# A graph attention layer and a top-2 expert layer on one core: score columns split earlier, idle TensorE products, x turned second half first, and rings of twelve tiles

## The chip, the core and the metric

The kernel runs on one core of a Trainium2 chip. TensorE multiplies matrices from SBUF into PSUM, VectorE and ScalarE work element by element, GpSimd does the same and issues the indirect DMAs, and SyncE issues the plain DMAs. Each engine takes its instructions in the order in which they are written and waits on semaphores for the others. The metric is the device time of one execution in microseconds (us).

## The reference

The input x has 64 graphs of 128 nodes with 128 features, and adj is a 0/1 matrix for each graph. Two layers follow, each added to its input.

```python
def gnn(h, adj, W, a):                       # h = layernorm(x)
    Wh = h @ W
    s1, s2 = Wh @ a[:128, 0], Wh @ a[128:, 0]
    e = leaky_relu(s1[:, :, None] + s2[:, None, :], 0.2)
    attn = softmax(where(adj > 0, e, -9e15), axis=2)
    return attn @ Wh
def ffn(xf, ...):                            # xf = layernorm(x), 8192 rows
    probs = softmax(xf @ gate_w + gate_b)    # 8 experts
    keep each row's two largest probs as weights cw
    return sum over e of cw[:, e] * (gelu(xf @ W1[e] + b1[e]) @ W2[e] + b2[e])
x = x + gnn(layernorm(x), adj, W, a)
x = x + ffn(layernorm(x), gate_w, gate_b, W1, b1, W2, b2)
```

## The kernel before, in words

**First half: the graph layer and the router.** The graphs are worked in 8 groups of 8 (GB = 8, NG = 8). For a group g, TensorE turns the eight 128x128 blocks of x (`turn_x`, into the PSUM tile `q_ps`, 1024 columns wide, in two halves of four blocks), ScalarE copies each half out (`copy_xT`), TensorE multiplies by the extended weights (`project`, into `wh_ps`), and ScalarE copies the product out with its normalisation (`copy_wh`, ten instructions; the last raises `wh_ready`). Two columns of this product are s1 and s2. VectorE splits them into a rounded part and a rest (`split_s`, two instructions into `s_cols`), TensorE transposes them into 32 rows of `q_ps`, ScalarE copies these rows out (`copy_s`, into `s_rows`), and TensorE builds the masked scores in both halves of `q_ps` (`score`: two products for the mask, one with `s_rows` moving, four with `s_rows` as weights, for each half). ScalarE copies the scores out, VectorE does the leaky step and the row maxima for both halves (`softmax_shift`, four instructions), and ScalarE takes the exponentials (`exp`). `attend` transposes the probabilities through `q_ps` (`copy_probsT` on ScalarE) and multiplies them with Wh into `at_ps`. VectorE reads that (`row_sums`, line 626, and `x1`, line 634), forms the new x, the layer norm and the router of the group before.

This is a software pipeline written out by hand. In turn i of the loop VectorE does `rows_and_first(i)`, then `softmax_shift(i + 1)`, then `split_s(i + 2)`, then the norms and the rest of the router of group i - 1. TensorE does `score(i + 1)`, `attend(i)`, `count_ranks(i - 2)`, `turn_x(i + 3)`, `project(i + 3)`. ScalarE does `copy_s(i + 1)`, `exp(i)`, both copies of scores, both of `probsT`, `copy_wh(i + 2)`, `copy_rank(i - 2)`, both copies of xT and the mask of group i + 2. `count_ranks` and `copy_rank` give each row its place in a table sorted by its pair of experts; VectorE turns the ranks into positions (`slots`, line 826), and GpSimd scatters each graph's rows to DRAM (`sort_rows`, line 338: eight indirect DMAs for a group, one after the other).

**Second half: the experts.** The sorted rows are read back as 91 tiles of 128 rows that share a pair of experts. For tile n SyncE loads `xt` (line 288; it first waits, on line 287, until the store of the tile that had the same slot has landed), ScalarE normalises (line 554), TensorE transposes (line 1340) and multiplies by W1 (line 1350), ScalarE applies gelu (line 545), TensorE multiplies by W2 (lines 1369 and 1371), VectorE combines, and GpSimd stores the tile by an indirect DMA (line 345). `xt` and the output tile `o_sb` are rings of XR = 8 slots.

At the start of the kernel TensorE runs 14 products of ones (`keep_busy`, line 1205) whose result nobody reads.

Of the kernel before, what the change touches and what calls it, by code (L numbers as in the profile page):

```python
# [5 lines left out]
F32 = mybir.dt.float32  # L6
# [7 lines left out]
P = 128  # L14
# [13 lines left out]
W2C = B1 + HC  # L28
B2C = W2C + HC * P
WCOLS = B2C + P  # L30
XR = 8
WR = 3
NO_TOKEN = 1 << 20
HALF_MASK = -(2.0 ** 52)
# [7 lines left out]
def build(nc, x, adj, W, a, gate_w, gate_b, W1, b1, W2, b2, out, sorted_rows):  # L42
# [7 lines left out]
    with ExitStack() as ctx:  # L50
# [172 lines left out]
        PL = 3  # L223
        OS = 2

        def bank(ps, g):
            return ps[:, g // 3, :], g % 3

# [157 lines left out]
        def _(act):  # L386
# [5 lines left out]
                    .then_inc(mask_ready, 1)  # L392

            def copy_xT(g, h):
                act.wait_ge(xT_done, 2 * g + h + 1)
                if g >= 1:
                    act.wait_ge(wh_done, g)
                nc.scalar.activation(xT[:, 4 * h:4 * h + 4, :].rearrange("d g n -> d (g n)"), q_ps[:, h * 512:(h + 1) * 512],  # L398
                                     ACT.Copy).then_inc(xT_ready, 1)
# [20 lines left out]
            def copy_s(g):  # L420
                act.wait_ge(s_done, g + 1)
                if g >= 1:
                    act.wait_ge(scores_done, 2 * g)
                nc.scalar.activation(s_rows[:, :], q_ps[0:32, 0:P], ACT.Copy).then_inc(s_ready, 1)

            def copy_scores(g, h):
                act.wait_ge(scores_done, 2 * g + h + 1)
# [68 lines left out]
            for i in range(NG):  # L496
                if i + 1 < NG:
                    copy_s(i + 1)
                exp(i)
                if i + 1 < NG:  # L500
                    copy_scores(i + 1, 0)
                    copy_scores(i + 1, 1)
                copy_probsT(i, 0)
                copy_probsT(i, 1)
                if i >= 1:
                    rough_rstd(i - 1)
                if i + 2 < NG:
                    copy_wh(i + 2)
                if i >= 2:
                    copy_rank(i - 2)  # L510
                if i + 3 < NG:
                    copy_xT(i + 3, 0)
                    copy_xT(i + 3, 1)
                if i >= 1:
                    exp_router(i - 1)
                if i + 2 < NG:
                    make_mask(i + 2)
# [53 lines left out]
        def _(dve):  # L571
# [467 lines left out]
            for i in range(NG):  # L1039
                if i == 0:  # L1040
                    for b in range(3):
                        row_sums(0, b)
                        for k in range(3 * b, min(3 * b + 3, GB)):
                            x1(0, k)
                    gates(0)
                else:
                    rows_and_first(i)
                if i + 1 < NG:
                    softmax_shift(i + 1)
                if i + 2 < NG:  # L1050
                    split_s(i + 2)
                if i == 0:
                    for k in range(GB):
                        of_x1(0, k)
                    for k in range(GB):
                        of_x(0, k)
                    norms(0)
                elif i < NG - 1:
                    norms_and_second(i)
                else:  # L1060
                    last_norms_and_second()
# [140 lines left out]
        def _(pe):  # L1202
            def keep_busy(count):
                for _ in range(count):
                    nc.tensor.matmul(q_ps[:, 0:512], ones_bf[:, 0:P], ones_bf[:, :], start=True, stop=True)

            pe.wait_ge(filled, 1)
            keep_busy(10)
            pe.wait_ge(centre_ready, 1)
# [8 lines left out]

            def turn_x(g):
                pe.wait_ge(x_loaded[g % XB], 16 * (g // XB) + 16)  # L1220
                for h in range(2):
                    if g == 1:
                        pe.wait_ge(xT_ready, 1 + h)
                    elif g == 2:
# [9 lines left out]
            def project(g):  # L1234
                if g >= 1:
                    pe.wait_ge(wh_ready, g)
                else:
                    pe.wait_ge(setup_act, 3)
                for k in range(GB):
                    if k % 4 == 0:  # L1240
                        pe.wait_ge(xT_ready, 2 * g + 1 + k // 4)
                    dst, o = bank(wh_ps, k)
                    last = nc.tensor.matmul(dst[:, o * WE:(o + 1) * WE], xT[:, k, :], w_ext[:, :], start=True, stop=True)  # L1243
                last.then_inc(wh_done, 1)

            def score(g):
# [5 lines left out]
                else:  # L1252
                    pe.wait_ge(probsT_ready, 2 * (g - 1))
                    pe.wait_ge(rank_ready, g - 3)
                nc.tensor.transpose(q_ps[0:32, 0:P], s_cols[:, :, :, :].bitcast(F32).rearrange("n h w g -> n (h w g)"),
                                    ident[:, :]).then_inc(s_done, 1)
                pe.wait_ge(s_ready, g + 1)
                pe.wait_ge(mask_ready, g + 1)
                for h in range(2):
                    cols = slice(h * 512, (h + 1) * 512)  # L1260
                    nc.tensor.matmul(q_ps[:, cols], mask_rows[:, :], ones_bf[0:32, :], start=True, stop=False)
                    nc.tensor.matmul(q_ps[:, cols], mask_diag[:, :], mask[:, g % 2, cols], start=False, stop=False)
                    nc.tensor.matmul(q_ps[:, cols], s_rows[:, :],  # L1263
                                     selector[:, h * 4:(h + 1) * 4, :].rearrange("k g m -> k (g m)"), start=False, stop=False)
                    for k in range(h * 4, (h + 1) * 4):
# [42 lines left out]
            turn_x(2)  # L1308
            project(2)
            for i in range(NG):  # L1310
                if i + 1 < NG:
                    score(i + 1)
                attend(i)
                if i >= 2:
                    count_ranks(i - 2)
# [13 lines left out]

            count_ranks(NG - 2)  # L1330
            turn_table(0)
            count_ranks(NG - 1)

            experts_bf = experts[:, :, :].bitcast(BF16)
# [80 lines left out]
```

## Time and profile before

| | |
|---|---|
| median of 3 runs | 407.04 us (406.85 to 407.87) |
| the profiled execution's own time | 406.91 us |
| its span, first to last instruction | 405.1 us |
| mean granted TensorE clock, as a share of full speed | 0.877 |
| busy share: TensorE products, VectorE, ScalarE, GpSimd | 79%, 60%, 61%, 44% |
| start of the first step of the loop, of the expert tiles' first transpose, of the last one's | 36.78, 181.27, 387.64 us |

The times in the profile count from the first instruction of the span. A wait is put down to the engine whose signal came last; "remote" says that the profile found no releaser, and "issue" that the engine waited for nothing that the profile shows. The granted clock is 1.00 at 2.4 GHz and 0.50 at 1.2 GHz. Starts of products are recorded, their ends are modelled.

### The profile page before, as it was taken

The numbers are of one execution on the slowest core, as the hardware profiler recorded it, in microseconds if no ns is written. First come the engines' busy times: TensorE is split into PE (matmuls) and PEld (weight loads), VectorE is DVE, ScalarE is ACT, GpSimd is POOL, SyncE is SP. The second block draws the span as 40 slices with busy tenths as digits, with TensorE's granted clock in tenths as the row PEclk, the third lists the DMA queues.
The fourth block names the chain that finished last, engine by engine and source line by source line (L and its number), as shares of the span: only waits on it lengthen the run. The fifth ranks groups of instructions, "written<-read, shape, count | busy, mean of one in ns | idle before, by whom it ended". The sixth has DMA issues, their size and how long they took to land.

```text
span 405.1 us, 9364 instructions
## 1 busy us (share of the span) xinstructions
PE 321.8 (79%) x2356; PEld 288.2 (71%) x2356; DVE 243.3 (60%) x1056; ACT 248.0 (61%) x796; POOL 178.9 (44%) x203
## 2 busy tenths in 40 slices
PE   6888979955863841338769999999999999999980
PEld 3667647743741641218668999999999999999970
DVE  4656596983849397673446656555655556556640
ACT  3665665734654240136447887778877787888840
POOL 5848000546061535673643444444434444444440
PEclk9977677888895668658989999999999999999996
DMA  7962130409710101131222221222222211122100
GB/s 202 298 186 63 43 104 8 125 29 203 93 54 8 47 22 41 47 89 41 61 56 59 55 68 47 55 57 56 69 60 62 68 40 52 51 54 67 35 0 0
DMA packets 42231, 28.07 MB, mean 69 GB/s; under 512 B 5188, under 2 KB 40030, under 8 KB 42182
## 3 DMA queue, kind: packets, MB, share of 16 engines
q1 hardware_dynamic: 37222, 18.69, 19.7%
q0 software_dynamic: 4960, 8.80, 7.1%
q8 instruction: 22, 0.36, 0.4%
q14 instruction: 27, 0.22, 0.2%
HBM read 16.78 MB, written 12.23 MB: 72 GB/s over the span
## 4 chain that ended last, share of the span: by engine, by line
PE 58%; DVE 18%; another core or an unknown queue 6%; issue 5%; ACT 5%; POOL 3%; DMA 2%; POOLq 0%; SPq 0%; DVEq 0%; ACTq 0%
PE at_ps L1371 21%; PE wh_ps L1350 19%; PE at_ps L1283 3%; PE at_ps L1369 3%; DVE rows L634 3%; PE q_ps L1340 2%; PE q_ps L1275 2%; DVE lrelu L607 2%; PE wh_ps L1243 2%; ACT hid L545 2%; DVE bn L654 2%; PE q_ps L1266 1%; DVE less_max L612 1%; PE q_ps L1263 1%
## 5 line engine op out<-in xcount | busy, mean ns | idle before, releaser
L345 POOL DMA_INDIRECT out_x<-o_sb,xt x91 | 89.6, 984 | 114.3 <-DVE o_sb L1170 105.9
L545 ACT ACTIVATE hid<-wh_ps,pair_w 128x128 f32<-128x128 f32 x364 | 103.9, 370 | 23.2 <-PE wh_ps L1350 22.7
L1371 PE MATMUL at_ps<-experts,hid 128*128 x728 | 112.3, 289 | 0.0
L338 POOL DMA_INDIRECT sorted_rows<-rows,pos x64 | 62.6, 979 | 90.6 <-DVE pos L835 73.2
L1350 PE MATMUL wh_ps<-xnT,pair_w 128*128 128x128 f32 x728 | 99.4, 280 | 3.9 <-DVE pair_w L843 3.8
L1371 PEld LDWEIGHTS at_ps<-experts,hid 128*128 128x128 f32 x728 | 96.7, 193 | 2.5
L1350 PEld LDWEIGHTS wh_ps<-xnT,pair_w 128*128 128x128 f32 x728 | 90.5, 196 | 5.0 <-DVE pair_w L843 4.3
L843 DVE COPY pair_w<-experts 128x258 f32 x182 | 54.4, 299 | 27.7 <-issue 18.5
L1167 DVE SCALAR_TENSOR_TENSOR o_sb<-at_ps,xt 128x128 f32<-128x128 f32 x91 | 31.9, 350 | 62.2 <-PE at_ps L1371 57.1
L554 ACT ACTIVATE xn<-xt 128x128 f32<-128x128 f32 x91 | 44.4, 489 | 12.6 <-DMA xt<-sorted_rows 7.3
L1369 PE MATMUL at_ps<-experts,ones_bf 65*128 x182 | 41.0, 225 | 5.6 <-ACT hid L545 5.5
L1170 DVE SCALAR_TENSOR_TENSOR o_sb<-at_ps,xt,o_sb 128x128 f32<-128x128 f32 x91 | 31.9, 351 | 3.2
L535 ACT ACTIVATE xnT<-q_ps 128x128 f32<-128x128 f32 x91 | 25.4, 279 | 12.6 <-PE q_ps L1340 4.7
L1283 PE MATMUL at_ps<-wh,probsT 128*128 128x139 f32 x128 | 27.4, 394 | 1.8 <-ACT probsT L448 1.8
L1283 PEld LDWEIGHTS at_ps<-wh,probsT 128*128 128x128 f32 x128 | 26.0, 293 | 3.6 <-issue 3.2
L1340 PE MATMUL q_ps<-ident,xn 128*128 128x128 f32 x91 | 25.4, 281 | 1.7 <-ACT xn L554 1.7
L626 DVE RECIPROCAL rowinv<-at_ps 128x3 f32<-128x3 f32 (+1 forms) x24 | 4.1, 170 | 35.4 <-PE at_ps L1283 27.4
L468 ACT ACTIVATE rank<-q_ps 128x252 f32<-128x252 f32 x8 | 3.0, 381 | 36.2 <-PE q_ps L1298 21.2
L1369 PEld LDWEIGHTS at_ps<-experts,ones_bf 65*128 65x128 bf16 x182 | 18.1, 99 | 7.8 <-issue 7.6
L1243 PE MATMUL wh_ps<-w_ext,xT 128*128 128x146 f32 x128 | 20.5, 320 | 3.4 <-ACT xT L398 3.4
L1243 PEld LDWEIGHTS wh_ps<-w_ext,xT 128*128 128x128 f32 x128 | 19.0, 216 | 5.2 <-issue 3.6
L1275 PE MATMUL q_ps<-ident,probs 128*128 128x128 f32 x64 | 14.7, 390 | 9.4 <-ACT probs L439 6.9
(198 smaller groups left out, 417.3 us busy)
## 6 DMA issues: line engine op xcount, KB each, us to landing
xt<-sorted_rows SPq DMA_DIRECT2D x91, 66.5 KB
xin<-in_x SPq DMA_DIRECT2D x8, 512.0 KB, 4.7
adj_sb<-in_adj SPq DMA_DIRECT2D x8, 512.0 KB
sorted_rows<-no_row SPq DMA_DIRECT2D x1, 1862.0 KB, 20.0
out_x<-o_sb,xt POOLq DMA_INDIRECT x91
experts<-in_L_ffn_W SPq DMA_DIRECT2D x1, 1024.0 KB, 8.9
experts<-in_L_ffn_W SPq DMA_DIRECT2D x2, 512.0 KB, 8.9
sorted_rows<-rows,pos POOLq DMA_INDIRECT x64
```

Source lines behind the costliest of these rows:

```text
L338: nc.gpsimd.indirect_dma_start(out=sorted_rows, out_offset=bass.IndirectOffsetOnAxis(ap=pos[:, t:t + 1], axis=0), in_=rows[:, t, :], in_of ...
L345: nc.gpsimd.indirect_dma_start(out=out_v, out_offset=bass.IndirectOffsetOnAxis(ap=xt[:, n % XR, TOK:TOK + 1].bitcast(I32), axis=0), in_=o_ ...
L545: last = nc.scalar.activation(hid[:, n % WR, q, :], wh_ps[:, n % WR, q * P:(q + 1) * P], ACT.Gelu, bias=pair_w[:, n % WR, k, B1 + c:B1 + c ...
L554: nc.scalar.activation(xn[:, n % 2, :], t[:, 0:P], ACT.Identity, bias=t[:, SHIFT:SHIFT + 1], scale=t[:, RSTD:RSTD + 1]).then_inc(xn_ready, 1)
L843: last = nc.vector.tensor_copy(pair_w[:, n % WR, k, :], experts[:, bass.ds(e, 1), 0:W2C])
L1167: nc.vector.scalar_tensor_tensor(out=o_sb[:, n % XR, :], in0=at_ps[:, n % 2, 0:P], scalar=t[:, CWA:CWA + 1], in1=t[:, 0:P], op0=ALU.mult, ...
L1243: last = nc.tensor.matmul(dst[:, o * WE:(o + 1) * WE], xT[:, k, :], w_ext[:, :], start=True, stop=True)
L1283: last = nc.tensor.matmul(dst[:, o * (WK + 1):(o + 1) * (WK + 1)], probsT[:, k, :], wh[:, g % WB, k, :], start=True, stop=True)
L1340: nc.tensor.transpose(q_ps[:, (n % 2) * 512:(n % 2) * 512 + P], xn[:, n % 2, :], ident[:, :]).then_inc(xnT_done, 1)
L1350: last = nc.tensor.matmul(wh_ps[:, n % WR, q * P:(q + 1) * P], pair_w[:, n % WR, k, c * P:(c + 1) * P], xnT[:, n % 2, :], start=True, stop ...
L1369: nc.tensor.matmul(at_ps[:, n % 2, cols], ones_bf[0:65, 0:P], b2_rows, start=True, stop=False)
L1371: last = nc.tensor.matmul(at_ps[:, n % 2, cols], hid[:, n % WR, k * HC + c, :], experts[:, bass.ds(e, 1), W2C + c * P:W2C + (c + 1) * P], ...
```

## The change

- VectorE does `split_s(i + 2)` ahead of `softmax_shift(i + 1)`, not behind it.
- The transposed score columns go to the second half of `q_ps`, so that the two mask products of the first half stand ahead of TensorE's wait for `copy_s`.
- From group 3 on, `turn_x`, `copy_xT` and `project` take the second half of the blocks first. The wait for `rank_ready` stays with the first half, which now comes second.
- `keep_busy_later` runs 6 products of ones ahead of `score(7)`, 12 ahead of `attend(7)` and 16 ahead of the last `count_ranks`.
- The rings of sorted tiles and of outputs have 12 slots, not 8.

```diff
--- before.py
+++ after.py
@@ -28,7 +28,7 @@
 W2C = B1 + HC
 B2C = W2C + HC * P
 WCOLS = B2C + P
-XR = 8
+XR = 12
 WR = 3
 NO_TOKEN = 1 << 20
 HALF_MASK = -(2.0 ** 52)
@@ -223,6 +223,9 @@
         PL = 3
         OS = 2
 
+        def turn_order(g):
+            return (0, 1) if g < 3 else (1, 0)
+
         def bank(ps, g):
             return ps[:, g // 3, :], g % 3
 
@@ -392,7 +395,7 @@
                     .then_inc(mask_ready, 1)
 
             def copy_xT(g, h):
-                act.wait_ge(xT_done, 2 * g + h + 1)
+                act.wait_ge(xT_done, 2 * g + 1 + turn_order(g).index(h))
                 if g >= 1:
                     act.wait_ge(wh_done, g)
                 nc.scalar.activation(xT[:, 4 * h:4 * h + 4, :].rearrange("d g n -> d (g n)"), q_ps[:, h * 512:(h + 1) * 512],
@@ -421,7 +424,7 @@
                 act.wait_ge(s_done, g + 1)
                 if g >= 1:
                     act.wait_ge(scores_done, 2 * g)
-                nc.scalar.activation(s_rows[:, :], q_ps[0:32, 0:P], ACT.Copy).then_inc(s_ready, 1)
+                nc.scalar.activation(s_rows[:, :], q_ps[0:32, 512:512 + P], ACT.Copy).then_inc(s_ready, 1)
 
             def copy_scores(g, h):
                 act.wait_ge(scores_done, 2 * g + h + 1)
@@ -509,8 +512,8 @@
                 if i >= 2:
                     copy_rank(i - 2)
                 if i + 3 < NG:
+                    copy_xT(i + 3, 1)
                     copy_xT(i + 3, 0)
-                    copy_xT(i + 3, 1)
                 if i >= 1:
                     exp_router(i - 1)
                 if i + 2 < NG:
@@ -1045,10 +1048,10 @@
                     gates(0)
                 else:
                     rows_and_first(i)
+                if i + 2 < NG:
+                    split_s(i + 2)
                 if i + 1 < NG:
                     softmax_shift(i + 1)
-                if i + 2 < NG:
-                    split_s(i + 2)
                 if i == 0:
                     for k in range(GB):
                         of_x1(0, k)
@@ -1204,6 +1207,11 @@
                 for _ in range(count):
                     nc.tensor.matmul(q_ps[:, 0:512], ones_bf[:, 0:P], ones_bf[:, :], start=True, stop=True)
 
+            def keep_busy_later(count):
+                pe.wait_ge(wh_ready, NG)
+                for _ in range(count):
+                    nc.tensor.matmul(wh_ps[:, 0, :], ones_bf[:, 0:P], ones_bf[:, :], start=True, stop=True)
+
             pe.wait_ge(filled, 1)
             keep_busy(10)
             pe.wait_ge(centre_ready, 1)
@@ -1218,7 +1226,7 @@
 
             def turn_x(g):
                 pe.wait_ge(x_loaded[g % XB], 16 * (g // XB) + 16)
-                for h in range(2):
+                for h in turn_order(g):
                     if g == 1:
                         pe.wait_ge(xT_ready, 1 + h)
                     elif g == 2:
@@ -1236,11 +1244,11 @@
                     pe.wait_ge(wh_ready, g)
                 else:
                     pe.wait_ge(setup_act, 3)
-                for k in range(GB):
-                    if k % 4 == 0:
-                        pe.wait_ge(xT_ready, 2 * g + 1 + k // 4)
-                    dst, o = bank(wh_ps, k)
-                    last = nc.tensor.matmul(dst[:, o * WE:(o + 1) * WE], xT[:, k, :], w_ext[:, :], start=True, stop=True)
+                for h in turn_order(g):
+                    pe.wait_ge(xT_ready, 2 * g + 1 + turn_order(g).index(h))
+                    for k in range(4 * h, 4 * h + 4):
+                        dst, o = bank(wh_ps, k)
+                        last = nc.tensor.matmul(dst[:, o * WE:(o + 1) * WE], xT[:, k, :], w_ext[:, :], start=True, stop=True)
                 last.then_inc(wh_done, 1)
 
             def score(g):
@@ -1252,14 +1260,15 @@
                 else:
                     pe.wait_ge(probsT_ready, 2 * (g - 1))
                     pe.wait_ge(rank_ready, g - 3)
-                nc.tensor.transpose(q_ps[0:32, 0:P], s_cols[:, :, :, :].bitcast(F32).rearrange("n h w g -> n (h w g)"),
+                nc.tensor.transpose(q_ps[0:32, 512:512 + P], s_cols[:, :, :, :].bitcast(F32).rearrange("n h w g -> n (h w g)"),
                                     ident[:, :]).then_inc(s_done, 1)
-                pe.wait_ge(s_ready, g + 1)
                 pe.wait_ge(mask_ready, g + 1)
                 for h in range(2):
                     cols = slice(h * 512, (h + 1) * 512)
                     nc.tensor.matmul(q_ps[:, cols], mask_rows[:, :], ones_bf[0:32, :], start=True, stop=False)
                     nc.tensor.matmul(q_ps[:, cols], mask_diag[:, :], mask[:, g % 2, cols], start=False, stop=False)
+                    if h == 0:
+                        pe.wait_ge(s_ready, g + 1)
                     nc.tensor.matmul(q_ps[:, cols], s_rows[:, :],
                                      selector[:, h * 4:(h + 1) * 4, :].rearrange("k g m -> k (g m)"), start=False, stop=False)
                     for k in range(h * 4, (h + 1) * 4):
@@ -1308,8 +1317,12 @@
             turn_x(2)
             project(2)
             for i in range(NG):
+                if i + 3 == NG + 1:
+                    keep_busy_later(6)
                 if i + 1 < NG:
                     score(i + 1)
+                if i + 3 == NG + 2:
+                    keep_busy_later(12)
                 attend(i)
                 if i >= 2:
                     count_ranks(i - 2)
@@ -1329,6 +1342,7 @@
 
             count_ranks(NG - 2)
             turn_table(0)
+            keep_busy_later(16)
             count_ranks(NG - 1)
 
             experts_bf = experts[:, :, :].bitcast(BF16)
```

## Rows read from the trace of the kernel before

**Rows 1.** Loop steps: length; busy (count) of PE, PEld, DVE, ACT, POOL; PEclk; DMA, GB/s.

```profile
36.78:53.49 16.71, 13.98 (x75) 11.40 (x76) 12.08 (x56) 10.90 (x32) 2.11 (x2) 0.80 0.22 64
53.49:69.62 16.13, 13.13 (x63) 9.80 (x62) 12.71 (x75) 8.70 (x27) 0.00 (x0) 0.68 0.23 66
69.62:83.64 14.02, 11.58 (x71) 9.39 (x69) 13.47 (x77) 9.88 (x29) 7.01 (x7) 0.88 0.34 106
83.64:106.40 22.76, 14.84 (x77) 12.18 (x78) 13.66 (x77) 10.64 (x31) 9.06 (x9) 0.78 0.80 128
106.40:124.86 18.46, 10.69 (x74) 8.08 (x71) 11.89 (x70) 10.74 (x32) 7.67 (x8) 0.90 0.19 42
124.86:143.57 18.71, 11.96 (x50) 8.78 (x50) 12.18 (x70) 6.62 (x18) 7.67 (x8) 0.64 0.09 29
143.57:156.23 12.66, 6.64 (x35) 5.82 (x35) 11.51 (x65) 4.06 (x12) 7.08 (x8) 0.73 0.12 37
```

**Rows 2.** Waits, longest first: total us, times, longest; the last is SyncE's queue.

```profile
DVE rowinv L626 <- PE at_ps L1283: 27.4, 6, 7.5
...
PE q_ps L1255 <- DVE s_cols L599: 13.5, 3, 9.7
...
PE q_ps L1275 <- ACT probs L439: 6.9, 1, 6.9
...
PE q_ps L1261 <- ACT s_rows L424: 2.9, 8, 0.4
...
DVE slot L826 <- ACT rank L468: 2.4, 1, 2.4
...
SPq L287 <- DMA out_x<-o_sb,xt: 40.9, 33, 2.8
```

**Rows 3.** Timeline of steps 2 and 6: start, us, engine, line, tiles, [idle before].

```profile
54.69 1.27 DVE L612 TENSOR_REDUCE less_max<-lrelu 128x4 f32<-128x512 f32 x2
...
56.31 0.34 PE L1255 MATMUL q_ps<-ident,s_cols 128*32 128x128 f32 x1 [2.08 <-DVE s_cols L599]
...
56.87 2.43 ACT L439 ACTIVATE probs<-lrelu,less_max 128x128 f32<-128x128 f32 x8
...
67.03 0.24 ACT L416 ACTIVATE x_gate<-wh_ps 128x16 f32<-128x16 f32 x1
...
127.67 0.40 PE L1255 MATMUL q_ps<-ident,s_cols 128*32 128x128 f32 x1 [9.72 <-DVE s_cols L599]
```

**Rows 4.** Timeline at the end of a burst of scatters, in step 4.

```profile
83.77 1.39 POOL L338 DMA_INDIRECT sorted_rows<-rows,pos  x1 [0.30 <-issue]
...
86.22 0.38 ACT L468 ACTIVATE rank<-q_ps 128x252 f32<-128x252 f32 x1 [4.12 <-remote]
...
86.74 1.60 PE L1231 MATMUL q_ps<-ident,xin 128*128 128x128 f32 x8 [4.69 <-ACT rank L468]
```

**Rows 5.** Stretches of the score products of steps 5 and 6, columns as in the first group.

```profile
109.50:113.10 3.60, 3.24 (x17) 1.82 (x17) 3.56 (x28) 3.08 (x10) 1.92 (x2) 1.00 0.06 20
127.60:133.40 5.80, 5.37 (x15) 3.04 (x15) 5.21 (x38) 3.20 (x10) 3.27 (x4) 0.50 0.10 34
```

**Rows 6.** Timeline of TensorE, transposes of xn among the expert tiles.

```profile
225.82 0.27 PE L1340 MATMUL q_ps<-ident,xn 128*128 128x128 f32 x1
...
227.94 0.27 PE L1340 MATMUL q_ps<-ident,xn 128*128 128x128 f32 x1
...
387.64 0.27 PE L1340 MATMUL q_ps<-ident,xn 128*128 128x128 f32 x1
```

**Rows 7.** Chain of work around one late expert tile: start, us, what.

```profile
337.48 3.97 DMA out_x<-o_sb,xt
...
342.98 1.47 DMA xt<-sorted_rows
```

**Rows 8.** Timeline of TensorE: four idle products at the start, and the last rank count.

```profile
11.49 1.03 PE L1205 MATMUL q_ps<-ones_bf 128*128 128x512 bf16 x4
...
177.34 0.39 PE L1294 MATMUL q_ps<-chosen,earlier 128*128 128x252 bf16 x1 [8.67 <-DVE small L808]
```

## The prediction, written before the change was timed

> **What bounds the kernel now.** I read the table of stretches first. It cuts the first half of the kernel at each start of the softmax's leaky step (line 607), which opens one turn of VectorE's loop, so a row is one step; the reader is to compare a row's length with VectorE's busy time and the granted clock [rows 1]. Steps 1 to 7 take 16.71, 16.13, 14.02, 22.76, 18.46, 18.71 and 12.66 us. VectorE is busy for 11.5 to 13.7 us of each. Step 3 is full: 14.02 us with 13.47 busy, 0.55 idle. The same floor, busy time plus 0.55, for the others gives 12.63, 13.26, 14.02, 14.21, 12.44, 12.73 and 12.06. So the loop can give back at most 4.08, 2.87, 0, 8.55, 6.02, 5.98 and 0.60, which is 28.1 us, before VectorE is the bound.
>
> Next the list of waits, for what VectorE lacks in those gaps: it waits for the attention product (line 1283), 27.4 us in six waits, of which 7.5 is one wait [rows 2]. What makes that product late is in the timeline. In step 2 (from 53.49) VectorE first does both leaky halves and both row maxima, and only then splits the score columns; TensorE stood 2.08 us for this split, transposed at 56.31, and the exponentials of the other half of the pipeline could not begin before 56.87, because the copy of the transposed columns stands ahead of them on ScalarE [rows 3]. The list has three such waits, 13.5 us: 9.72 in step 6, 2.08 in step 2, so 1.70 in step 1.
>
> Second cause: a held result. While GpSimd issues its eight scatters of sorted rows in a row, TensorE's finished products are seen late: the rank counts were done on TensorE, and ScalarE stood 4.12 us for no releaser that the profile names, until 86.22, about a microsecond after the last scatter of the burst (83.77, 1.39 long). TensorE then stood 4.69 us for that copy before turning x [rows 4]. Third: after the 9.72 us pause the score products ran at a granted clock of 0.50 and took 5.8 us; the same products at 1.00 took 3.6 [rows 5].
>
> From about 181 us on, TensorE sets the pace of the expert tiles. Transposes of xn, one per tile, come 2.12 us apart where nothing disturbs; from 225.82 to 387.64 there are 74 periods in 161.82 us, where 74 x 2.12 is 156.88. So 4.94 us are lost [rows 6]. The chain of work shows one loss: a store of 3.97 us, then the load into the slot it frees, 1.47 us, and ScalarE waits on that load [rows 7]. SyncE waits 33 times for such stores, 40.9 us in all [rows 2]: with eight slots the load is never far ahead.
>
> **The change, part by part.** The profiled execution took 406.91 us (span 405.1, 1.8 around it); the median is 407.04. I sum against 406.91.
>
> *Split ahead of the shift.* Two VectorE instructions, together 0.30 us, move ahead of four that take 2.5. TensorE may transpose 0.35 us after a step begins instead of 2.82 (56.31 less 53.49). The row maxima are ready 0.30 later: the first came 1.9 us into the step (54.69 plus about 0.65, less 53.49), so 2.2 now, still ahead of the 3.38 at which the exponentials began [rows 3]. The delay costs nothing while that cover holds, 0.30 a step if it doesn't. The new place adds a wait: the split stands for ScalarE's copy_wh, with the whole shift queued behind it. That copy ended at 67.27, 2.35 ahead of step 3 [rows 3].
>
> *Columns of s into the second half of q_ps.* Two mask products run while ScalarE copies s_rows. TensorE lost 0.36 us there in each of eight scores, 2.9 in all [rows 2]; that is what a score on the path saves.
>
> *x turned second half first.* The turn need not wait for rank_ready at its first half, so part of the 4.69 us stand in step 4 goes. It cannot all go: ScalarE executes copy_rank ahead of both copies of x, and 86.22 to 86.74 shows TensorE released only by it [rows 4]. Below nothing: no more instructions, so a loss is excluded; above: four of the eight transposes, half of 1.60, 0.80 a turn. It is in step 4's term.
> The Trainium skill, "TensorE: Matmul & The Clock Gate" (Architectural detail, on queue depths), says that ScalarE is a strict first-in, first-out queue. By that rule the copy of the second half still stands behind copy_rank, and this edit alone gives the 0.80 and not 4.69; the trace agrees.
>
> *Idle products.* Six, twelve and sixteen products of 512 columns, 0.26 us each by the four of 1.03 [rows 8], so 1.5, 3.1 and 4.1 us, and at most twice that at half clock. They stand ahead of pauses of 9.72, 6.9 and 8.67 us [rows 2, 3, 8], which hide them; uncovered they cost those sums. What they can give is the clock: up to 2.2 us (5.8 less 3.6) for the scores of step 6 [rows 5].
> The skill, same page (HAM oscillation), says that a pause which lasts puts the clock back to its low level; by that, filling only the front of a pause may be for nothing, as in the third rival below. No row here shows a pause filled in part.
>
> *The terms.* Step 1: between 1.70 plus 0.36, which is 2.06, and 4.08; I take 3.0, as part of the clock (0.80) should return with the pause. Step 2: between 2.44 and 2.87; 2.7. Step 3: 0. Step 4: between 0 (results held to the end of a burst anyway) and 8.55; half, 4.3, since the counts now come earlier in the burst, and step 3, with 7.01 us of scatters, lost nothing [rows 1]. Step 5: 0 to 6.02; half, 3.0. Step 6: 2.46 plus 0.36 is 2.8 without the clock, 5.98 at the floor; I take 4.2, the 2.8 and some two thirds of 2.2. Step 7: 0. Ahead of step 1 one score's 0.4. After step 7, VectorE waits 2.4 us for a rank copy [rows 2]: 0 to 2.4, half, 1.2. Loop in all: 18.8.
>
> *Twelve slots.* Four more tiles, 8.5 us, of lead for each load; a store of 3.97 no longer reaches ScalarE. 0 to 4.94; I take 4.5. SyncE issues four more loads before the first store; nothing waits behind them but later loads.
>
> Sum: 18.8 plus 4.5 is 23.3; 406.91 less 23.3 is **383.6 us**. Its own range is 378 to 389.
>
> **Rivals.**
> *Held results pin the steps.* If everything TensorE finishes in a burst is still seen only at its end, steps 4 and 5 keep their length and step 6 gives 2.8: 3.0, 2.7, 2.8, 0.4 and 4.5 are 13.4: 393.5. For it: 86.22 [rows 4]. Against: step 3 has scatters too and no loss [rows 1].
> *All floors reached.* 28.1, 0.4, 2.4 and 4.94 are 35.8: 371.1. Against it: burst after burst, step after step must clear.
> *The idle products buy no clock.* The six end 1.5 us into a pause of 9.72; if the rest of it still lowers the clock, step 6 gives 2.8, not 4.2, and the time is 385.0, inside the forecast's own range. For it: 0.50 after that pause [rows 5].
> *The split waits.* If copy_wh comes later than a step's start, the whole shift stands behind it in each of six steps. It has 2.35 us in hand. Against the 13.4 of the first rival it decides from 2.2 us past the start (13.4 / 6); at 3 us it is 18 less 13.4, 411.5.
> *No change:* the loop only moves its waits and loads were hidden anyway; 407. Against: 2.08 and 9.72 are plain waits on one instruction's place.
>
> **How the numbers follow.** Forecast 0.39, no clock 0.15, held 0.24, floors 0.13, split waits 0.05, no change 0.04. Between 372 and 396 lie the first three cases, 0.78, and the upper edge of the floors' case, whose 371.1 would need every microsecond: the range. A measurement of this kernel tells about 0.3%, 1.2 us, from no change. Faster 0.91, same 0.04, slower 0.05.
>
> **What the next profile would show.** Right: no wait of line 1255 for the split but in step 6; steps 1, 2 and 6 of 12.6 to 14 us; waits of line 626 down from 27.4 to some 12; SyncE's 33 store waits mostly gone and transposes of xn 2.12 apart throughout. Wrong: line 468 still released by nothing local after 4 us in steps 4 and 5 (held); line 597 idle before it for copy_wh (split waits); line 626 idle at half clock (idle products for nothing). The forecast falls if steps 4 to 6 keep 18 us.

## The result, and the profile after

The changed kernel takes 394.28 us (median of 10 runs, 391.71 to 397.76) where the kernel before takes 407.45 (10 runs). The ratio is 0.967, 95% interval 0.963 to 0.970: faster by 3.3%, or 13 us. That is inside the range, but 10.7 us above the forecast of 383.6, and within a microsecond of the rival whose held results pin the steps (393.5).

The profiled execution of the changed kernel took 398.09 us (span 396.4, 1.7 around it), 3.8 above its median. So it accounts for 8.8 of the 13 us; a second one (below) took 396.70. In the changed file the softmax's leaky step is line 610, the split 600 and 602, the transposed columns 1263, the attention product 1292, the copy of ranks 471, the scatters 341 and the transposes of xn 1354.

First the table of stretches, cut as in [rows 1] at the leaky steps, which are 1 to 7 again; the last row is the score of step 6, as in [rows 5].

```profile
37.31:50.92 13.61, 10.63 (x64) 8.76 (x63) 11.49 (x56) 9.36 (x29) 0.98 (x1) 0.87 0.26 72
50.92:64.17 13.25, 11.12 (x69) 8.98 (x68) 12.67 (x75) 9.53 (x31) 0.00 (x0) 0.87 0.28 80
64.17:79.02 14.85, 10.46 (x65) 8.48 (x63) 13.59 (x78) 8.50 (x26) 7.95 (x8) 0.89 0.35 104
79.02:99.20 20.18, 14.56 (x77) 12.34 (x78) 13.60 (x78) 10.93 (x32) 7.66 (x8) 0.75 0.83 137
99.20:117.61 18.41, 11.26 (x75) 8.05 (x73) 11.89 (x69) 10.61 (x32) 7.66 (x8) 0.92 0.23 47
117.61:134.59 16.98, 14.62 (x62) 10.10 (x62) 12.03 (x69) 6.33 (x18) 7.67 (x8) 0.69 0.10 32
134.59:146.87 12.28, 6.12 (x35) 5.30 (x35) 11.38 (x66) 4.06 (x12) 6.75 (x7) 0.72 0.12 35
117.75:123.08 5.33, 5.33 (x16) 3.04 (x16) 5.33 (x23) 3.46 (x11) 1.09 (x2) 0.50 0.00 0
```

Step 2 stands at VectorE's floor now (12.67 busy of 13.25), and step 1 is 2.1 us above its busy time. Steps 4, 5 and 6 are far from theirs: 20.18, 18.41 and 16.98 with 13.60, 11.89 and 12.03 busy. The score of step 6 still runs at the lower clock.

The list of waits says the same (total, times, longest), against [rows 2].

```profile
SPq L290 <- DMA out_x<-o_sb,xt: 30.7, 25, 2.7
...
ACT rank L471 <- remote: 22.7, 4, 7.1
...
DVE rowinv L629 <- PE at_ps L1292: 20.7, 6, 7.3
...
PE q_ps L1263 <- DVE s_cols L602: 6.4, 1, 6.4
...
DVE rowinv L629 <- remote: 5.8, 2, 4.4
```

VectorE's wait for the attention product has a second row, without a releaser, in the kernel before too; [rows 2] leave it out:

```profile
DVE rowinv L626 <- remote: 7.9, 3, 5.4
```

TensorE waits for the split once instead of three times, 6.4 us instead of 13.5: that edit did what it says. VectorE waited 27.4 and 7.9 us for the attention product, 35.3 in all, and waits 20.7 and 5.8, 26.5 in all, now: three quarters are left. And ScalarE's copy of ranks stands 22.7 us for no releaser in the profile.

How step 2 begins now, against [rows 3], from the timeline:

```profile
50.82 0.18 DVE L602 TENSOR_TENSOR s_cols<-wh,s_cols 128x16 fp32r<-128x16 f32 x1
...
51.11 0.27 PE L1263 MATMUL q_ps<-ident,s_cols 128*32 128x128 f32 x1
...
52.89 1.28 ACT L442 ACTIVATE probs<-lrelu,less_max 128x128 f32<-128x128 f32 x4 [1.21 <-DVE less_max L615]
```

The split is ready before the leaky step starts (50.92), the transpose follows 0.19 into the step instead of 2.82, and the exponentials now wait for the row maxima, their real input.

Then the burst that ends with step 3, against [rows 4], from the timelines of GpSimd, ScalarE and TensorE:

```profile
78.02 0.96 POOL L341 DMA_INDIRECT sorted_rows<-rows,pos  x1 [0.30 <-issue]
...
80.33 0.38 ACT L471 ACTIVATE rank<-q_ps 128x252 f32<-128x252 f32 x1 [4.00 <-remote]
...
74.63 0.67 PE L1307 MATMUL q_ps<-rank,ident 128*128 128x252 f32 x2
75.14 0.60 PE L1239 MATMUL q_ps<-ident,xin 128*128 128x128 f32 x4
80.86 1.09 PE L1239 MATMUL q_ps<-ident,xin 128*128 128x128 f32 x4 [5.11 <-ACT rank L471]
```

The second half of x is turned at 75.14, ahead of the ranks, as the new order allows. But the rank counts were done on TensorE at 75.3, and ScalarE, free from 76.33 on, sees them at 80.33, 1.35 us after the record of the last scatter ends (78.98). The rest of TensorE's queue stands 5.11 us behind it. In the second profiled execution the rank copy went at 76.19 without a wait, and the next result was held instead: ScalarE stood 3.76 us, until 80.41, for the turned half of x.

In step 5 the same thing holds two engines at once; the run of eight scatters starts at 103.27:

```profile
106.54 2.14 PE L1292 MATMUL at_ps<-wh,probsT 128*128 128x139 f32 x16 [0.30 <-ACT probsT L451]
...
109.91 1.47 PE L1213 MATMUL wh_ps<-ones_bf 128*128 128x512 bf16 x6
...
108.96 0.18 DVE L629 RECIPROCAL rowinv<-at_ps 128x3 f32<-128x3 f32 x1 [1.89 <-PE at_ps L1292]
...
112.10 0.96 POOL L341 DMA_INDIRECT sorted_rows<-rows,pos  x1 [0.30 <-issue]
...
114.65 0.18 DVE L629 RECIPROCAL rowinv<-at_ps 128x3 f32<-128x3 f32 x1 [4.39 <-remote]
...
114.83 0.38 ACT L471 ACTIVATE rank<-q_ps 128x252 f32<-128x252 f32 x1 [4.98 <-remote]
...
117.75 0.39 PE L1263 MATMUL q_ps<-ident,s_cols 128*32 128x128 f32 x1 [6.38 <-DVE s_cols L602]
```

The attention product ends at 108.7. Its first part is read inside the run of scatters (108.96). VectorE, which waits for the next part from 110.3, and ScalarE, which waits for the ranks, go on at 114.65 and 114.83, 1.6 and 1.8 us after the last scatter's record. Only then can VectorE finish its rows and reach the split. TensorE's pause between the rank counts, which end at 109.75, and the transpose at 117.75 is 8.0 us, of which the six idle products (109.91 to 111.38) fill the front; [rows 3] had 9.72. So what is left of it is not the split's place; it is the held product.

The Trainium skill, "Perfetto Trace Analysis" (Summary: the profiler window per engine type), says that a DMA issued by GpSimd is recorded until its descriptors are written, and that the spreading of a semaphore stands in no engine's record. The trace agrees as far as it goes: releases 1.35 to 1.8 us past the last record, and waits with no releaser.

The tiles, against [rows 6], from TensorE's timeline (the 17th and the 91st transpose of xn):

```profile
221.32 0.27 PE L1354 MATMUL q_ps<-ident,xn 128*128 128x128 f32 x1
...
378.85 0.27 PE L1354 MATMUL q_ps<-ident,xn 128*128 128x128 f32 x1
```

74 periods in 157.53 us, 2.13 each, where there were 161.82. SyncE still waits 25 times for stores, 30.7 us, but ScalarE's nine waits for loads, 7.3 us before and of the kind in [rows 7], are gone: the loads are far enough ahead.

### The profile page after: what moved, and what is told of

Read it like the earlier page. It is cut to its first block, busy times and chain, and to the rows that moved or that the text cites. A ratio compares the mean times of both kernels' runs of the same rounds, so it can differ in the third digit from the quotient of the medians.

```text
span 396.4 us, 9425 instructions
## 1 busy us (share of the span) xinstructions
PE 322.4 (81%) x2390; PEld 289.1 (73%) x2390; DVE 244.0 (62%) x1056; ACT 248.3 (63%) x796; POOL 178.1 (45%) x203
## 3 DMA queue, kind: packets, MB, share of 16 engines
q1 hardware_dynamic: 37222, 18.69, 20.2%
## 4 chain that ended last, share of the span: by engine, by line
PE 62%; DVE 16%; another core or an unknown queue 6%; ACT 5%; issue 5%; POOL 3%; DMA 1%; POOLq 0%; DVEq 0%; ACTq 0%
PE at_ps L1385 22%; PE wh_ps L1364 21%; PE at_ps L1292 4%; PE at_ps L1383 3%; PE q_ps L1354 3%; DVE rows L637 2%; PE wh_ps L1251 2%; PE q_ps L1284 2%; ACT probs L442 2%; DVE bn L657 1%; ACT wh L416 1%; DVE less_max L615 1%; DMA xin<-in_x 1%; PE q_ps L1275 1%
## 5 line engine op out<-in xcount | busy, mean ns | idle before, releaser
L548 ACT ACTIVATE hid<-wh_ps,pair_w 128x128 f32<-128x128 f32 x364 | 103.8, 369 | 30.7 <-PE wh_ps L1364 30.1
L1385 PE MATMUL at_ps<-experts,hid 128*128 x728 | 113.7, 292 | 0.0
L1364 PE MATMUL wh_ps<-xnT,pair_w 128*128 128x128 f32 x728 | 100.6, 283 | 2.8 <-issue 1.5
L1385 PEld LDWEIGHTS at_ps<-experts,hid 128*128 128x128 f32 x728 | 98.3, 196 | 2.4
L1364 PEld LDWEIGHTS wh_ps<-xnT,pair_w 128*128 128x128 f32 x728 | 92.4, 199 | 4.0 <-issue 2.1
L1292 PE MATMUL at_ps<-wh,probsT 128*128 128x139 f32 x128 | 25.7, 377 | 2.8 <-ACT probsT L451 2.8
L1292 PEld LDWEIGHTS at_ps<-wh,probsT 128*128 128x128 f32 x128 | 24.3, 277 | 4.6 <-issue 4.4
L471 ACT ACTIVATE rank<-q_ps 128x252 f32<-128x252 f32 x8 | 3.1, 389 | 38.1 <-remote 22.7
L442 ACT ACTIVATE probs<-lrelu,less_max 128x128 f32<-128x128 f32 x64 | 19.5, 386 | 7.3 <-DVE less_max L615 7.3
L1284 PE MATMUL q_ps<-ident,probs 128*128 128x128 f32 x64 | 13.0, 360 | 13.0 <-ACT scores L433 7.0
```

Source lines behind the costliest of these rows:

```text
L548: last = nc.scalar.activation(hid[:, n % WR, q, :], wh_ps[:, n % WR, q * P:(q + 1) * P], ACT.Gelu, bias=pair_w[:, n % WR, k, B1 + c:B1 + c ...
L1292: last = nc.tensor.matmul(dst[:, o * (WK + 1):(o + 1) * (WK + 1)], probsT[:, k, :], wh[:, g % WB, k, :], start=True, stop=True)
L1364: last = nc.tensor.matmul(wh_ps[:, n % WR, q * P:(q + 1) * P], pair_w[:, n % WR, k, c * P:(c + 1) * P], xnT[:, n % 2, :], start=True, stop ...
L1385: last = nc.tensor.matmul(at_ps[:, n % 2, cols], hid[:, n % WR, k * HC + c, :], experts[:, bass.ds(e, 1), W2C + c * P:W2C + (c + 1) * P], ...
```

## The experiments

Eleven further kernels ran, and the changed one once more. Ratios are to the kernel before, run beside each on the same chip, with 95% intervals.

**Held results: all scatters late.** The changed kernel with the scatters of seven groups behind the loop.

```
+            pool.wait_ge(place_step, PL * (NG - 1))
             for g in range(NG - 1):
-                pool.wait_ge(place_step, PL * (g + 1))
                 sort_rows(g * GB, (g + 1) * GB)
```

> The changed kernel, with all scatters of the first seven groups moved behind the loop. The total gets longer, by up to the 56 scatters of 1.27 us that now stand alone (71 us, less what lay there before); what counts are the steps. Held theory: with no scatter in the loop no result is held, so steps 4 to 6 fall to the floor of VectorE's work plus 0.55, 12.5 to 14.5 us, and no wait of 4 us of the rank copy is without a releaser. Clock rival: they stay at 17 us or more.

440.34 us in one run, as the tiles start late. Its steps 4 to 6:

```profile
78.16:92.10 13.94, 11.99 (x76) 9.81 (x75) 13.36 (x77) 10.16 (x31) 0.00 (x0) 0.88 0.99 173
92.10:104.59 12.49, 11.36 (x67) 8.48 (x65) 11.86 (x69) 9.88 (x29) 0.00 (x0) 0.86 0.03 5
104.59:117.62 13.03, 11.16 (x58) 8.57 (x59) 11.93 (x68) 6.32 (x18) 0.00 (x0) 0.74 0.00 0
```

Without scatters beside them the steps fall to VectorE's floor, 16.1 us less in the three. Step 3, which the forecast had at no loss, falls too, 14.85 to 13.91.

**Held results: the scatters spaced.** The changed kernel; groups 0 to 4 send three scatters, then two, then three.

```
             for g in range(NG - 1):
                 pool.wait_ge(place_step, PL * (g + 1))
-                sort_rows(g * GB, (g + 1) * GB)
+                if g + 4 <= NG:
+                    sort_rows(g * GB, g * GB + 3)
+                    pool.wait_ge(ln_step, LN * (g + 3))
+                    sort_rows(g * GB + 3, g * GB + 5)
+                    pool.wait_ge(x1_ready, g + 4)
+                    sort_rows(g * GB + 5, (g + 1) * GB)
+                else:
+                    sort_rows(g * GB, (g + 1) * GB)
```

> The changed kernel, with the eight scatters of each of the first five groups issued in three parts: three at once, two after the norms of that turn, three after the next x1. Held theory: a result of TensorE that falls some 5 us or more after the start of an unbroken burst is seen only as the burst lands; with no burst longer than three, the results are seen when they are done, steps 4, 5 and 6 (20.2, 18.4 and 17.0 us between leaky starts) fall to 14 to 16, and the time to 385 to 390 us. Clock rival: the steps are long because TensorE runs at 1.2 GHz in them; then they keep their length and the time stays at 394 us.

383.20 us, ratio 0.942 (0.938 to 0.946). Steps 4 to 6:

```profile
78.51:92.50 13.99, 11.92 (x77) 9.88 (x76) 13.42 (x78) 10.13 (x31) 8.00 (x9) 0.88 0.97 182
92.50:105.52 13.02, 11.38 (x67) 8.35 (x65) 11.95 (x70) 9.86 (x29) 8.00 (x9) 0.87 0.40 77
105.52:118.36 12.84, 10.98 (x60) 8.02 (x61) 11.99 (x68) 6.31 (x18) 8.00 (x9) 0.87 0.13 42
```

The same floors, with as many scatters inside the steps as before (8.00 us of GpSimd). So neither their number nor their bytes makes the steps long. The edit breaks the runs of scatters and also moves scatters to other places of the step; which of the two ends the holds was not separated. No wait of the rank copy without a releaser is left. This version beats the kernel before by 23 us and, going by the two ratios, the changed kernel by 10.

**The same edit on the kernel before**, with none of the change.

> The kernel before with one edit: the eight scatters of sorted rows of groups 0 to 4 go out three at once, two behind the statistics of a later group and three behind its last row of x1, instead of eight in a row. If held results are what lengthens steps 4 to 6, this alone, without any edit of the change, takes most of what those steps lie above their floors: 22.76, 18.46 and 18.71 us come down to some 15 each, which is about 14 us, so 393; steps 1 and 2 (16.7 and 16.1), which have no scatters, stay. If the split's place and the clock are what lengthens them, the split still stands behind the shift here: step 6 keeps its 18 to 19 us and the kernel gains at most 3 us (403 or more).

396.76 us, ratio 0.965 (0.960 to 0.970): the spacing alone is worth what the whole change is.

```profile
80.52:96.53 16.01, 13.10 (x73) 10.93 (x74) 13.47 (x78) 9.73 (x30) 7.67 (x9) 0.79 0.89 154
96.53:112.55 16.02, 11.94 (x73) 9.96 (x74) 11.85 (x70) 10.96 (x33) 7.68 (x9) 0.89 0.44 69
112.55:128.80 16.25, 11.62 (x49) 9.14 (x50) 12.18 (x71) 6.51 (x18) 7.97 (x9) 0.68 0.10 34
```

These three steps lose 11.7 us against 59.9 before (expected: 14). They still lie 2 to 3.4 us each above the changed kernel's spaced steps; the split is late there as before, and TensorE waits for it four times, 10.0 us in all. Steps 1 and 2 did not stay as expected (17.92 and 13.83 for 16.71 and 16.13); their sum went down by 1.1.

**The split alone**, on the kernel before.

```
-                if i + 1 < NG:
-                    softmax_shift(i + 1)
                 if i + 2 < NG:
                     split_s(i + 2)
+                if i + 1 < NG:
+                    softmax_shift(i + 1)
```

> The kernel before with one edit of the change: the split ahead of the shift. The whole change with eight slots gained 8.1 us. If the split's place is what carried the loop, steps 1 and 2 come to about 14 and 13.3 us and step 6 loses 1 to 2, steps 4 and 5 stay within a microsecond of the changed kernel's 20.2 and 18.4: 400 to 402. If turned halves, the columns' place or idle products carry half, the gain is 4 us or less: 403.

404.10 us, ratio 0.986 (0.981 to 0.991). Steps 1, 2 and 4:

```profile
35.50:51.29 15.79, 11.57 (x62) 9.91 (x62) 13.46 (x55) 9.33 (x30) 3.44 (x2) 0.78 0.23 66
51.29:64.54 13.25, 11.03 (x70) 8.97 (x70) 12.70 (x74) 9.48 (x29) 0.00 (x0) 0.87 0.28 81
...
79.52:102.55 23.03, 16.48 (x77) 13.80 (x79) 13.65 (x77) 10.64 (x31) 7.67 (x8) 0.63 0.84 127
```

By the ratio 5.9 us, of the 8 that all loop edits give together (next but one). Step 2 has its floor by this edit alone. Step 1 was expected at 14; it starts 1.8 us earlier than in the changed kernel and ends 0.4 later. Step 4 was expected near 20.2 and kept its length. The turned halves and the place of the columns did not run alone.

**Twelve slots alone**, on the kernel before.

```
-XR = 8
+XR = 12
```

> The kernel before with rings of 12 slots and nothing else of the change. Theory: the longer lead takes the late loads off the path, and only that; from the 17th transpose of xn to the last 157.5 us instead of 161.8, and the time 407.0 less 4.3, so 402.7 us (ratio 0.989). Rival: the four more loads crowd the first tiles (the changed kernel's first 16 periods were 48.3 us long, 44.6 before), and that gives back 3.7: about 406.4 us, ratio 0.998.

403.83 us, ratio 0.992 (0.989 to 0.995), 3.1 us. The 17th and 91st transposes stand at 226.62 and 385.14, so 74 periods in 158.52 us, 3.3 less than before. The loop of this kernel is that of the kernel before, yet its steps 3 and 4 differ:

```profile
68.14:85.95 17.81, 11.45 (x78) 9.05 (x79) 13.68 (x77) 10.25 (x30) 7.96 (x8) 0.94 0.29 90
85.95:105.65 19.70, 17.60 (x90) 14.61 (x90) 13.44 (x77) 11.93 (x34) 7.66 (x8) 0.71 0.86 152
```

So a burst of scatters can make step 3 long too; the 14.02 us of [rows 1] are one execution's.

**The change with eight slots**, the same line the other way.

> The changed kernel with rings of 8 slots again. Theory: the loop alone gives what the ring does not, so 394.3 plus 4.3, about 398.6 us (ratio 0.978), steps as in the changed kernel, and the 74 last periods back at about 161.8 us. Rival: the ring costs in the first tiles what it gains later; then 394.5 us, ratio 0.968.

398.53 us, ratio 0.980 (0.976 to 0.985): 8 us for the loop. The two parts, 3.1 and 8, make 11 of the 13 us, which is within their intervals. Its 74 periods take 161.77 us.

**Without idle products.** The changed kernel without its three calls of keep_busy_later.

> The changed kernel without its 34 idle products. If they buy clock, as the forecast had it, step 6 is some 1.4 us longer and the time rises to about 396. If they fall into pauses that a held result sets, as the rival has it, neither the steps nor the clock after the pauses change, and the time stays within 1 us of 394.3.

Ratio 0.969 (0.964 to 0.974), where the change has 0.967: nothing that can be told apart, though the intervals leave room for some 2 us. Steps 4 and 6:

```profile
80.46:100.28 19.82, 17.29 (x79) 14.61 (x80) 13.42 (x77) 11.29 (x34) 7.65 (x8) 0.62 0.96 148
...
117.40:134.54 17.14, 10.63 (x49) 7.98 (x50) 12.04 (x69) 6.33 (x18) 7.70 (x8) 0.70 0.09 32
```

Step 6 is 17.14 for 16.98. And step 4 lasts 19.82 at a granted clock of 0.62 where the changed kernel has 20.18 at 0.75: the mean clock does not set the length of step 4.

**Spaced, without idle products**, to see whether they pay once nothing is held.

> The spaced version without the 34 idle products. In the changed kernel itself leaving them out moved the ratio from 0.967 to 0.969, within the intervals. If a clock gain was there but hidden by held results, it shows here, where nothing is held in steps 4 to 6: step 6 and the last count grow by 1 to 2 us, ratio 0.946 or more. If the products buy nothing, the ratio stays at 0.942, within 0.003.

Ratio 0.940 (0.937 to 0.943), the same as with them (0.942). The score of step 6, first with the products, then without, and the whole of step 5 without:

```profile
105.66:108.86 3.20, 3.17 (x15) 1.84 (x15) 3.20 (x9) 1.89 (x7) 2.59 (x3) 1.00 0.13 43
...
107.82:112.39 4.57, 4.54 (x15) 2.69 (x15) 4.57 (x19) 3.26 (x11) 3.33 (x4) 0.65 0.14 45
...
92.24:107.68 15.44, 11.77 (x61) 9.07 (x59) 11.84 (x69) 9.77 (x29) 7.99 (x9) 0.78 0.36 69
```

A score that is 1.37 us shorter buys nothing: step 6 is 12.84 with the products and 12.90 without, within 1 us of VectorE's busy time in both. That the products made it shorter is not shown, as TensorE also stood 3.67 us ahead of it without them. Step 5 is another matter. It takes 15.44 us here and 13.01 in the spaced version, as a result is held again:

```profile
101.64 0.95 POOL L341 DMA_INDIRECT sorted_rows<-rows,pos  x1 [0.30 <-issue]
...
103.46 0.18 DVE L636 RECIPROCAL rowinv<-at_ps 128x3 f32<-128x3 f32 x1 [3.36 <-PE at_ps L1299]
```

The eight scatters of that step stand only 0.6 us apart between their three parts, and VectorE goes on 0.9 us after the last. The profiles of the first and third try below show the same (step 5 of 15.54 and 15.59 us), those of the spaced version and of the second try do not. So spacing by three, two and three makes holds rarer and does not end them.

**The changed kernel once more**, for its profile.

> The changed kernel once more, for a second profile beside one that lay 3.8 us above its median. If the first 16 tile periods of that profile (48.3 us, where the kernel before had 44.6) come from the change, they are 48 again; if they are chance, they fall to some 44.5, with the steps of the loop the same within 0.3 us.

396.70 us; steps 4 to 6 are 19.82, 18.46 and 17.03 (step 4 at a clock of 0.60). The first 16 tile periods are 47.9 us again, but over all profiles save that of the late scatters (55.9) they are 42 to 48 in no order of the edits: 44.5 for the change with eight slots, 46.1 for twelve slots alone, 47.2 for the split alone. What sets them was not settled.

**Three tries to space the last groups too.** In the spaced version 19 scatters still go out in a row from 130.36 to 154.07, beside the last group's choice on VectorE:

```profile
148.67 0.23 DVE L787 SCALAR_TENSOR_TENSOR key<-top,r_exp 128x64 f32<-128x64 f32 x1 [1.75 <-remote]
...
154.29 0.23 DVE L801 TENSOR_TENSOR key<-top,place 128x64 f32<-128x64 f32 x1 [1.80 <-remote]
...
157.91 0.39 DVE L830 TENSOR_TENSOR chosen<-class_no,small 128x224 bf16<-128x224 f32 x1
```

These instructions wait only for VectorE's own results, up to 1.8 us each; from line 774 (145.86) to the choice it is 12.1 us.

The first try moves group 6 behind the choice, among the first tiles' stores:

```
-            for g in range(NG - 1):
+            for g in range(NG - 2):
...
-            last = (NG - 1) * GB
+            last = (NG - 2) * GB
```

> The changed kernel with spaced scatters, and with those of group 6 moved among the stores of the first tiles, beside those of group 7. With spaced scatters alone (383.2) 18 scatters still go out in a row from 130.4 to 153.1, and inside that run the last group's chain on VectorE takes 12.1 us from its first keys to its chosen slots, where the changed kernel took 3.0. If a run of scatters holds results of every engine, VectorE's own too, the chain returns to about 3 us and the time falls by some 8 us, to 375. If that chain was late for another reason, or if 14 scatters among the stores make GpSimd late for the stores (2.56 us of GpSimd a tile against a tile's 2.12), the time stays at 383 or rises to 386.

```profile
152.10 0.22 DVE L774 TENSOR_REDUCE small<-key 128x8 f32<-128x64 f32 x1
...
155.37 0.39 DVE L830 TENSOR_TENSOR chosen<-class_no,small 128x224 bf16<-128x224 f32 x1
```

The chain is 3.3 us again: that reading holds. But the ratio is 0.944 (0.939 to 0.950), no gain. The first 16 tile periods take 47.3 us for 41.9 in the spaced version and the 74 later ones 163.6 for 157.7, as the expectation's rival had it; and steps 5 and 6 of this profile are 2.5 and 1.4 us longer.

The second splits group 6 around the last choice and gives group 7 one scatter behind every second store:

> The changed kernel with the scatters of every group spaced: groups 0 to 4 as in the spaced version (ratio 0.942), those of group 6 three, two and three with the last group's choice and places between them, those of group 7 one behind every second store of the first sixteen tiles. In the spaced version the last group's chain took 12.1 us inside 18 scatters in a row, and its 16 first tile periods 41.9 us where 16 of 2.12 are 33.9, with stops of 6.8 and 3.2 us beside back-to-back scatters and stores. If runs of GpSimd's indirect transfers hold other engines' results, the chain comes down by some 6 us (group 5's eight still run on into it) and the first tiles by some 4: ratio about 0.92, 373 us. If the stops belong to the tiles' start itself, or if the late scatters hold the last tiles' loads back, the ratio stays at 0.94.

Ratio 0.950 (0.947 to 0.953), worse. The first transpose of xn came at 155.92 for 161.56, so the chain's gain is there, but tile 21 waits for its load, since its rows are sorted last:

```profile
213.58 0.49 ACT L567 ACTIVATE xn<-xt 128x128 f32<-128x128 f32 x1 [6.20 <-DMA xt<-sorted_rows]
```

The third puts group 7 back behind every store:

> The version with every group's scatters spaced, but with group 7's two at once and then one behind every store, as in the kernel before. One behind every second store ended with tile 21 waiting 6.2 us for its load, since its rows were sorted last, and the 74 late periods took 167.8 us where 157.7 stood with the earlier scatters; the last group's chain had come down, so that the first transpose of xn came at 155.9 instead of 161.5. If both readings hold, the gain of 5.6 stays and the wait goes: 383 less 5.6 is some 377 us, ratio 0.927. If five scatters in a row ahead of the first tiles hold these, the gain is given back there: 383 again.

383.50 us, ratio 0.938 (0.933 to 0.942), not to be told from the spaced version. The first transpose came at 157.45, the load was in time, and the first 16 periods took 47.7 us for 41.9: the gain was given back. Part went in step 5, which is 2.6 us longer here. Seven scatters stand in a row ahead of the first tiles (157.62 to 166.16); that they cost the rest was not shown, as the first periods vary by as much between profiles.

## Why the prediction missed its likeliest case

The terms of the sum beside the profile, both against the execution of 406.91 us; a step is its length, the first line is the start of step 1 (37.31 for 36.78), the ninth the time from the end of step 7 to the first transpose of xn (26.16 for 25.04).

| term | forecast gain, us | in the profile, us |
|---|---|---|
| ahead of step 1 | 0.4 | -0.53 |
| step 1 | 3.0 | 3.10 |
| step 2 | 2.7 | 2.88 |
| step 3 | 0 | -0.83 |
| step 4 | 4.3 | 2.58 |
| step 5 | 3.0 | 0.05 |
| step 6 | 4.2 | 1.73 |
| step 7 | 0 | 0.38 |
| after step 7 | 1.2 | -1.12 |
| first 16 tile periods | 0 | -3.74 |
| 74 tile periods | 4.5 | 4.29 |
| sum | 23.3 | 8.79 |

**Right.** Steps 1 and 2 came as costed, by the split's place: TensorE's waits of 2.08 and 1.70 are gone. The delay of the row maxima cost nothing, but not for the reason given: the cover is gone, as the exponentials begin 1.97 us into step 2 and wait 1.21 us for the maxima (52.89); the step is bound by VectorE. Twelve slots gave 4.29 for 4.5, and 3.3 when they stood alone. The rivals in which the split waits for copy_wh, or in which nothing changes, did not come. The turn's order gave its early half (75.14) and no more. By the rule of the Trainium skill's "TensorE: Matmul & The Clock Gate" (Architectural detail, on queue depths), ScalarE takes its work strictly in order; the trace agrees, the copies of x following copy_rank from 80.61 on.

**Wrong: the terms of steps 4 and 5.** The forecast took half of what lies above the floors, "since the counts now come earlier in the burst, and step 3, with 7.01 us of scatters, lost nothing". Both reasons failed. Coming earlier does not help a result that is seen only at the end of the burst: the counts, done at 75.3, were read at 80.33. And step 3 is no proof that a burst is harmless: it lasts 14.85 in the changed kernel, 13.91 and 14.01 where the burst is gone or broken, and 17.81 with twelve slots alone, where step 4 takes 19.70. So the 2.58 of step 4 in the table need not be the change's. [rows 4] had shown the mechanism, and the rival had its price: it gives 13.4, the medians 13.2. That the two are so close is luck: in the profile step 4 gave 2.58 instead of nothing, step 6 gave 1.73 of the rival's 2.8, and the first tiles took 3.74 back, which the sum had at 0. The range had been drawn to take this rival in, and the time fell near its upper edge.

**Wrong: step 6's clock.** Two thirds of 2.2 us were to come from idle products. The score still took 5.33 us at 0.50, and leaving the products out moved no time that could be told apart. The third rival was right on this, and its reason is sharper than it was put: the pause has another owner. The wait for the split in [rows 3] was read as the split's place; 8.0 of its 9.72 us stayed, as the split stands behind rows that the held attention product releases at 114.65. Nor would the clock have paid alone: with nothing held in step 6, a score at 1.00 and one at 0.65 gave the same step.

**Wrong: after step 7.** A rank copy was to come 1.2 sooner. It is a held result too, before and after the change: ScalarE stands 6.70 us for it before (158.44), 6.64 now (149.46), and no row names a releaser in either.

**Ahead of step 1** one more thing was missed. The split now stands where GpSimd still splits the experts' second bias:

```profile
35.01 2.13 POOL L370 TENSOR_TENSOR b_raw<-b_rest,b_part 65x1024 f32<-65x1024 f32 x1
...
35.89 1.29 DVE L600 CAST s_cols<-wh 128x16 fp32r<-128x16 f32 x1
```

The cast takes 0.16 us elsewhere (50.62) and 1.29 here; it ends at 37.18, GpSimd's instruction at 37.14. The Trainium skill, "SBUF — State Buffer" (Who interferes with whom), says that a cast of VectorE can take a port pair that it shares with GpSimd, and that the later of the two then stands until the other is done; the trace agrees to 0.04 us.

**What stays open.** Why a run of scatters delays other engines' results was not shown, only that it does, that runs broken into threes and twos do so less often, and that VectorE's own results suffer as TensorE's do. Whether the breaks or the new places of the scatters help was not separated. The 2.4 and 3.8 us between the changed kernel's profiles and its median lie most likely in the first tiles; that was not shown either.

## What to carry to other kernels

Before an instruction is moved to end a wait, ask whether the wait's releaser was itself late for a result that no row names as late; a releaser called remote, ending a microsecond behind a run of GpSimd's indirect transfers, is such a sign. Then break the run at places with slack before the order of anything else is tuned: here that alone was worth as much as five edits, 3.5% against 3.3%, and both together 5.8%. Look at more than one profile, as the holds move from one execution to the next. And look for the next run: spaced in one place, scatters collect in another, and one that comes late starves its reader.

## What the runs showed of the hardware

Eight scatters of 0.95 us, 0.30 apart, held finished results of TensorE for 5 to 6 us, until 1.1 to 1.8 us past the last record, while a result of the same step was read inside the run (108.96). With breaks of 0.6 us in the run, VectorE was held in three profiles of five. In 19 such scatters VectorE's waits for its own earlier results grew to 1.8 us. A cast of 0.16 us took 1.29 beside a GpSimd instruction. The granted clock fell to 0.60 in a step whose length did not change.
